# Filler products in TensorE's waits, router work moved, and silu tables loaded at another place, in a four-layer attention and expert kernel

**Profile.** The page is one execution under the profiler, slowest core; times in us unless marked ns, Lnnn a source line. Parts: engine busy times, 40 slices in busy tenths (PEclk is TensorE's granted clock), DMA queues, the critical chain, the costliest instruction groups (busy, mean ns, idle before and its releaser), DMA issues. The chain is left out here.

```text
span 363.7 us, 7001 instructions; the slowest of 8 cores (360.5 to 363.7 us)
## 1 busy us (share of the span) xinstructions
PE 313.5 (86%) x2452; PEld 251.8 (69%) x2452; DVE 259.8 (71%) x562; ACT 177.6 (49%) x392; POOL 167.0 (46%) x179
## 2 busy tenths in 40 slices
PE   8988999898995777959898888889987999877995
PEld 3657889886795545739798887546654565667994
DVE  3798887954588667855599994577777566359685
ACT  3576567533744365617765523135431364434631
POOL 1499441721225619011425945779543640125752
PEclk9999999998998788999999999899997799989999
DMA  7868406381000650015064000650000000530000
GB/s 172 281 204 216 105 2 236 85 155 54 1 2 1 180 226 0 3 58 205 19 218 157 1 2 0 205 187 3 3 0 2 0 2 2 211 138 2 1 2 29
DMA packets 12094, 30.60 MB, mean 84 GB/s; under 512 B 4118, under 2 KB 7963, under 8 KB 10140
## 3 DMA queue, kind: packets, MB, share of 16 engines
q1 hardware_dynamic: 12060, 30.16, 27.1%
HBM read 29.89 MB, written 0.26 MB: 83 GB/s over the span
## 5 line engine op out<-in xcount | busy, mean ns | idle before, releaser
L129 DVE TENSOR_TENSOR moe_wl<-moe_raw,moe_wh 128x768 fp32r<-128x768 f32 x39 | 42.3, 1092 | 11.9 <-ACT moe_wh L121 11.8
L121 ACT CAST moe_wh<-moe_raw 128x768 fp32r<-128x768 f32 x47 | 39.1, 838 | 6.3 <-PE L1moe_psY L2442 6.3
L1522 ACT ACTIVATE L_pT<-L_psE 128x1024 f32<-128x1024 f32 x20 | 20.5, 1025 | 37.8 <-PE L_psE L1486 37.8
L2373 POOL TENSOR_TENSOR L1moe_hl<-L1moe_hf,L1moe_hh 128x256 fp32r<-128x256 f32 (+1 forms) x24 | 20.2, 842 | 30.8 <-ACT L1moe_hh L2700 30.3
L1501 DVE TENSOR_REDUCE L_mxp<-L_psS 128x8 f32<-128x1024 f32 (+2 forms) x24 | 24.7, 1041 | 6.4 <-PE L_psS L1477 6.2
L546 POOL TENSOR_TENSOR moe_wl<-moe_raw,moe_wh 128x1024 fp32r<-128x1024 f32 x9 | 21.4, 2380 | 8.4 <-ACT moe_wh L536 7.7
L2426 PE MATMUL L1moe_psGU<-L1in_xh,moe_wh 128*128 128x256 f32 (+1 forms) x96 | 20.0, 290 | 4.2 <-issue 2.7
L129 POOL TENSOR_TENSOR moe_wl<-moe_raw,moe_wh 128x768 fp32r<-128x768 f32 x10 | 18.4, 1844 | 6.3 <-DVE L3moe_hl L2373 4.3
L536 POOL CAST moe_wh<-moe_raw 128x1024 fp32r<-128x1024 f32 x9 | 11.8, 1308 | 20.4 <-PE l_psY L703 19.7
L1344 POOL TENSOR_TENSOR L_kbh<-L_kh,mask 128x512 fp32r<-128x512 f32 x12 | 13.1, 1091 | 13.6 <-DVE L_kl L1337 13.1
L2426 PE MATMUL L1moe_psGU<-L1in_xh,moe_wl 128*128 128x256 f32 (+1 forms) x96 | 19.1, 280 | 0.0
(11 more groups left out here) (469 smaller groups left out, 1062.0 us busy)
## 6 DMA issues: line engine op xcount, KB each, us to landing
moe_raw<-in_L_pack SPq DMA_DIRECT2D x15, 1152.0 KB, 7.6
moe_raw<-in_L_attn SPq DMA_DIRECT2D x12, 512.0 KB, 7.5
moe_raw<-in_L_pack SPq DMA_DIRECT2D x2, 768.0 KB, 5.2
x<-in_x SPq DMA_DIRECT2D x1, 256.0 KB, 3.1
w_L1q<-in_L_xattn_Wq SPq DMA_DIRECT2D x1, 256.0 KB
w_L1d<-in_L_xattn_Wkv_dca SPq DMA_DIRECT2D x1, 256.0 KB
w_L1o<-in_L_xattn_Wo SPq DMA_DIRECT2D x1, 256.0 KB
w_L2q<-in_L_xattn_Wq SPq DMA_DIRECT2D x1, 256.0 KB
```

The source lines that it names most:

```text
L121: copy(self.c.wh[:, s], self.c.raw[:, s]).then_inc(self.s_hi, 1)
L129: ops.tensor_tensor(self.c.wl[:, s], self.c.raw[:, s], self.c.wh[:, s].bitcast(F32), ALU.subtract).then_inc(self.s_lo, 1)
L1522: nc.scalar.activation(pT[m % 2][:], psE[:], ACT.Exp, scale=SCALE).then_inc(s_ex, 1)
L2373: ops.tensor_tensor(hl[u % SETS][ch][0:rows, :], hf[m % NB][0:rows, :], hh[u % SETS][ch][0:rows, :].bitcast(F32), ALU.subtract).then_inc(s ...
```

**Old kernel.**

- time: 367.49 us, median of 2 (367.39 to 367.59)
- the profiled execution's own time: 365.44 us
- its span, slowest core: 363.7 us (cores 360.5 to 363.7)
- mean granted TensorE clock of a core: 0.942 to 0.962
- TensorE matmul busy: 313.5 us (86%)
- VectorE busy: 259.8 us (71%)
- ScalarE busy: 177.6 us (49%)
- GpSimd busy: 167.0 us (46%)

**Computes.**

```python
x = x + L0_xattn(layernorm(x), ctx)            # 16 heads of 128, key length 128
x = x + L0_ffn(layernorm(x))                   # 8 experts, top 2, width 128
x = x + L1_xattn(layernorm(x), ctx)            # 16 heads of 16, per-head norms, two key segments
x = x + L1_ffn(layernorm(x))                   # 16 experts, top 6, width 176
x = x + L2_xattn(layernorm(x), ctx, pos, pos)  # 32 heads of 8, rotated q and k
x = x + L2_ffn(layernorm(x))                   # int8 linear layer
x = x + L3_xattn(layernorm(x), ctx, pos, pos)  # as L2
x = x + L3_ffn(layernorm(x))                   # 16 experts, top 4, plus one shared expert, width 128

# an expert layer
logits = h @ gate_w.T
scores = softmax(logits)                       # L1; L0 takes a softmax of the top logits, L3 a sigmoid
                                               # (L3 ranks scores + bias and renormalizes)
y = sum over e of cw[:, e] * ((silu(h @ w_gate[e].T) * (h @ w_up[e].T)) @ w_down[e].T)
```

**Modification.**

- In L0's and L3's experts the exp of the logits is no longer ScalarE's: GpSimd computes e to the power of them (`pow`, base from a new constant tile `c.euler`, set by a memset). In L1's experts ScalarE keeps it.
- `silu_and_others` is loaded by hand at the end of L0's attention and of L2/L3's attention.
- In L0 and L3 the comparisons (`ranks`) are issued earlier on VectorE: in L0 after the first `hidden`, in L3 in unit 0. L3's low halves of units 0 and 1 go from GpSimd to VectorE.
- In L0 the value products for L1's attention come after `down(U - 3)` and the means of the weights after `down(U - 2)`, in other banks; ScalarE copies them at its end. Before, both stood ahead of `down(0)`.
- Filler products: 5 at the end of L0's and L1's experts; 8 ahead of the first `down` of L3; in L1's attention 2 before the first `pe_TM` and 10 in step 1; in L2/L3's attention 5, 3 and 5 in place of 2 in the `pe_TM` of steps 0, 1 and 8.

```diff
@@ -897,6 +898,7 @@
                 nc.vector.memset(c.mean_rows[:], 1.0 / DM).then_inc(s_nothing, 1)
+                nc.vector.memset(c.euler[:], 2.718281828459045).then_inc(s_nothing, 1)
                 dve.wait_ge(c.s_tokens, 16)
@@ -1007,6 +1009,7 @@
                         nc.scalar.copy(c.w_means[:, 0, :], means).then_inc(s_meansc, 1)
+                nc.scalar.preload_act_table_set("silu_and_others")
 
@@ -1504,7 +1507,7 @@
             wait(pe, s_kh if L1 else s_kl, made_tk[0])
-            c.pe_keep_clock(psT[:], 2)
+            c.pe_keep_clock(psT[:], 2 if L1 else {0: 5, 1: 3, 8: 5}.get(m, 2))
             wait(pe, s_mx, (m + 1) * ND)
@@ -1734,6 +1737,7 @@
                     pe_TQ(pe, 1)
+                    c.pe_keep_clock(nowhere, 2)
                 pe.wait_ge(s_sel, 1)
@@ -1741,6 +1745,8 @@
                         pe_O(pe, m - 1)
+                    if L1 and m == 1:
+                        c.pe_keep_clock(psO[:], 10)
                     pe_scores(pe, ms=m + 1 if ahead(m + 1) else None, me=m)
@@ -2053,6 +2059,8 @@
                 inp.act_exact(act, 0, tbank)
+                if not L1:
+                    nc.scalar.preload_act_table_set("silu_and_others")
 
@@ -2299,7 +2307,8 @@
 
-    POOL_LOWS = {"L0": range(3, 8), "L1": range(8), "L3": [0, 1, 2, 3, 12, 13, 14, 15, 16]}[name]
+    POOL_LOWS = {"L0": range(3, 8), "L1": range(8), "L3": [2, 3, 12, 13, 14, 15, 16]}[name]
+    soon = name in ("L0", "L3")
     following = NextAttention(c, after) if after else None
@@ -2336,7 +2345,8 @@
         s_wm, s_wmc = S("w_means_made"), S("w_means_copied")
-        wmeans = psY[1][:].rearrange("p b d -> p (b d)")
+        wmeans = psGU[2][:].rearrange("p b d -> p (b d)")
+        vbanks = psGU[0:B] if kn else psY[2:2 + B]
 
@@ -2449,8 +2459,6 @@
                             pe.wait_ge(s_lc, B)
-                        if after == "L1" and u == 1:
-                            pe.wait_ge(s_wmc, 1)
                         for t in range(B):
@@ -2467,22 +2475,31 @@
                     following.pe_K(pe, psY[3], 1)
-                    for b in range(B):
-                        following.pe_V(pe, psY[2 + b], b)
-                if after == "L1":
-                    pe.wait_ge(s_lc, B)
-                    for i, m in enumerate(("L2", "L3")):
-                        for k in range(KC):
-                            last = nc.tensor.matmul(wmeans[:, i * DM:(i + 1) * DM], c.mean_rows[:], c.w[m + "q"][:, k, :],
-                                                    start=k == 0, stop=k == KC - 1)
-                    last.then_inc(s_wm, 1)
+                    if not kn:
+                        for b in range(B):
+                            following.pe_V(pe, vbanks[b], b)
                 for u in range(U):
                     if u + LOOK < U:
                         gate_up(u + LOOK)
                     if early_kv and u == 2 // EX:
 
-                        pe.wait_ge(following.s_vc, B)
+                        pe.wait_ge(following.s_kc if kn else following.s_vc, B)
+                    if shared and u == 0:
+                        c.pe_keep_clock(psY[3][:].rearrange("p b d -> p (b d)"), 8)
                     down(u)
+                    if kn and u == U - 3:
+                        for b in range(B):
+                            pe.wait_ge(s_h, U - GU + b + 1)
+                            following.pe_V(pe, vbanks[b], b)
+                    if kn and u == U - 2:
+                        pe.wait_ge(s_h, U - 1)
+                        for i, m in enumerate(("L2", "L3")):
+                            for k in range(KC):
+                                last = nc.tensor.matmul(wmeans[:, i * DM:(i + 1) * DM], c.mean_rows[:], c.w[m + "q"][:, k, :],
+                                                        start=k == 0, stop=k == KC - 1)
+                        last.then_inc(s_wm, 1)
+                if after is not None:
+                    c.pe_keep_clock(psGU[(U * NCH - 1) % GU][:].rearrange("p b d -> p (b d)"), 5)
 
@@ -2545,35 +2562,10 @@
                 low_next()
-                dve.wait_ge(s_lc, B)
-                if not shared:
-                    link(v.tensor_reduce(col[:], lg[:], AX.X, ALU.max))
-                    v.tensor_tensor(tmp[:], lg[:], bc(col[:], 2, E), ALU.subtract).then_inc(s_d, 1)
-                if rt:
-                    rt.dve_reduce(dve)
-                for u in range(LOOK):
-                    low_next()
-                    hidden(u)
-                if rt:
-                    rt.dve_fill(dve)
-                if kn:
-                    kn.dve_means(dve)
-                dve.wait_ge(s_e, 1)
-                if shared:
-                    link(v.tensor_scalar(tmp[:], key[:], 1.0, None, ALU.add))
-                    link(v.reciprocal(val[:], tmp[:]))
-                    dve.wait_ge(c.s_late, c.n_late)
-                    link(v.tensor_tensor(key[:], val[:], bc(bias[:], 1, B), ALU.add))
-                else:
-                    if name == "L1":
-                        link(v.tensor_reduce(col[:], key[:], AX.X, ALU.add))
-                        link(v.reciprocal(col[:], col[:]))
-                        link(v.tensor_tensor(val[:], key[:], bc(col[:], 2, E), ALU.mult))
-                def gates():
+                def ranks(ranked):
 
 
                     dve.wait_ge(s_z, 1)
-                    ranked = key if shared else val if name == "L1" else lg
                     flat = ranked[:].rearrange("p b e -> p (b e)")
@@ -2589,6 +2581,32 @@
                     link(v.tensor_scalar(rank[:], rank[:], float(TOP), None, ALU.is_lt))
+
+                def softmax():
+
+                    dve.wait_ge(s_e, 1)
+                    link(v.tensor_reduce(col[:], key[:], AX.X, ALU.add))
+                    link(v.reciprocal(col[:], col[:]))
+                    link(v.tensor_tensor(val[:], key[:], bc(col[:], 2, E), ALU.mult))
+
+                def sigmoid():
+
+                    dve.wait_ge(s_e, 1)
+                    link(v.tensor_scalar(tmp[:], key[:], 1.0, None, ALU.add))
+                    link(v.reciprocal(val[:], tmp[:]))
+                    dve.wait_ge(c.s_late, c.n_late)
+                    link(v.tensor_tensor(key[:], val[:], bc(bias[:], 1, B), ALU.add))
+
+                def gates():
+
+                    if name == "L1":
+                        ranks(val)
+                    elif name == "L0":
+                        dve.wait_ge(s_e, 1)
+                        if not soon:
+                            ranks(lg)
+                    elif not soon:
+                        ranks(key)
                     vals = key if name == "L0" else val
@@ -2600,11 +2618,38 @@
 
+                dve.wait_ge(s_lc, B)
+                if not shared:
+                    link(v.tensor_reduce(col[:], lg[:], AX.X, ALU.max))
+                    v.tensor_tensor(tmp[:], lg[:], bc(col[:], 2, E), ALU.subtract).then_inc(s_d, 1)
+                elif soon:
+                    v.tensor_scalar(tmp[:], lg[:], -1.0, None, ALU.mult).then_inc(s_d, 1)
+                if not soon and rt:
+                    rt.dve_reduce(dve)
+                for u in range(LOOK):
+                    low_next()
+                    hidden(u)
+                    if soon and u == 0:
+                        if not shared:
+                            ranks(lg)
+                        if rt:
+                            rt.dve_reduce(dve)
+                if rt:
+                    rt.dve_fill(dve)
+                if kn:
+                    kn.dve_means(dve)
+                if shared:
+                    sigmoid()
+                elif name == "L1":
+                    softmax()
+
                 added = 0
                 for u in range(U):
                     low_next()
                     if u + LOOK < U:
                         hidden(u + LOOK)
+                    if soon and shared and u == 0:
+                        ranks(key)
                     if u == LAG:
@@ -2621,6 +2666,11 @@
                     inp.pool_rstd(pool, b)
+                flat = lambda a: a.rearrange("p b e -> p (b e)")
+                if soon:
+                    pool.wait_ge(s_d, 1)
+                    nc.gpsimd.tensor_tensor(flat(key[:]), c.euler[:, 0:B * E], flat(tmp[:]), ALU.pow).then_inc(s_e, 1)
+
                 def lows(u):
@@ -2672,10 +2722,10 @@
                     nc.scalar.copy(lg[:, ds(b, 1), :], logits[b].rearrange("p (a e) -> p a e", a=1)).then_inc(s_lc, 1)
-                if shared:
+                if not soon and shared:
                     act.wait_ge(s_lc, B)
                     nc.scalar.activation(key[:], lg[:], ACT.Exp, scale=-1.0).then_inc(s_e, 1)
-                else:
+                elif not soon:
                     act.wait_ge(s_d, 1)
@@ -2708,12 +2758,9 @@
                     rt.act_functions(act)
-                if early_kv:
+                if early_kv and not kn:
                     for b in range(B):
-                        following.act_V(act, psY[2 + b], b)
```

(9 more changed lines are left out.)

**After the run.** The changed kernel takes 353.7 us (median; 351.6 us the fastest) against 366.1 us for the kernel before in its runs beside it. Now and then some cores are granted a markedly lower clock throughout (one execution took 376.5 us for that); such executions are left out of every ratio. The forecast was 358.5 us with a range of 352.5 to 364.5.

The account below looks back on a forecast made before the run. Near stage borders short chains between engines, and TensorE's half clock after waits, bound the kernel. Terms 2.5 + 3.8 + 1.5 + 2.2 + 0.8 + 0.5 = 11.3 us, 9 kept: 358.5 us from 367.5, range 352.5 to 364.5.

Parts of the forecast that it names:

- the two mechanisms: Near stage borders: a shortened router path, and waits filled so that TensorE keeps its full clock; 11.3 us together.
- L0's value and mean products, moved from TensorE's packed stretch into its late waits, and the earlier comparisons save 2.5 us: L0's experts: about 4.4 us of products moved into the tail and earlier ranking leave VectorE as the limit; 2.5 us saved.
- In L3 the table load and exp take 1.3 us off the chain to the first down, eight fillers give 1.5 us, earlier comparisons 1 us: L3's experts: earlier table load 1.3 us, eight fillers keeping the clock 1.5 us, earlier ranks in units 2 to 4 1 us.
- The fall at 322 us: L3's experts, 322 to 324: clock at 0.50 with TensorE full; eight filler products were to keep the clock, worth 1.5 us.
- L1's attention gains 3.7 us: 1.5 at its start, 1.5 from ten fillers in a wait, 0.7 from small ones: Clock at 118 to 120: 1.5 us; ten fillers in the wait from 136 to 138: 1.5 us; smaller ones before: 0.7 us.
- In L2/L3's attention the fillers come after the clock has fallen, so 0.5 us: L2/L3's attention: fillers come only after the clock has fallen, so only 0.5 us was taken.
- The end of L1's experts gives 0.8 us: Border behind L1's experts: a clock gain of 0.8 us.
- Of 11.3 us some is lost, so 9 stay: Whole kernel: VectorE and ScalarE end some waits, so 9 of 11.3 us stay, 358.5 us from 367.5.
- The strongest way to the other side: late value products, fillers at half clock, a slow pow on GpSimd: Value products lengthen L0's tail 2 us, half-clock fillers delay real work 3 us, pow is slow; it ends at 369 us.
- the three that the forecast priced: Half-clock stretches at 118 to 120, behind L1's attention wait from 136 to 138, and at 322 to 324; 1.5 us each.

**Why the prediction was right, and where it was not.**

The forecast was 358.5 us, mainly because TensorE would wait less at the stage borders and keep its full clock there. It came to 353.7 us, inside the range, and the direction and the two mechanisms hold: an earlier router path, and waits filled so that the clock stays up. The main cause of the gain (12.4 us between the medians, 12.8 in the mean span of the cores) is that waits of TensorE were filled or removed, and with them stretches in which it ran at 1.2 GHz: they fell from 32 to 7 us per core, and the mean granted clock rose from 0.955 to 0.989. With all new filler products taken out of the changed kernel it took 360.7 us; with the fillers alone in the kernel before it took 360.4 us. So about half of the gain is the fillers' (over half of that in the attention of L2/L3). The other half is the router's earlier work in the expert stages, and by itself it is mostly not clock: without the new fillers TensorE still spends 29.4 us at 1.2 GHz. Compared on cores without a fall, L3's experts are 3.0 us shorter and L0's 1.6 us; the rest, estimated at some 8 us, is clock.

The Trainium skill describes this gate in "TensorE: Matmul & The Clock Gate", Part 1: 1.2 GHz after idleness and 2.4 GHz under load; its section "HAM oscillation — how this bites in real kernels" tells of a kernel in which a wait for data throttles TensorE, so that the next stretch of work starts at half clock, each time anew. The traces agree: with L3's exp back on ScalarE, TensorE waited 2.53 us ahead of its first down there, and the 2 us behind that (314.5 to 316.5) were granted 0.50.

Point by point:

- *L0's value and mean products, moved from TensorE's packed stretch into its late waits, and the earlier comparisons save 2.5 us.* Over-sized: the stage gained 1.6 us. With these products put back early the kernel took 354.0 us, ratio 0.9649 against 0.9652, and on cores without a fall the stage grew by 0.7 us. With the comparisons behind unit 1 again it grew by 1.1 us on such cores. So 4.4 us taken off a packed TensorE shorten the stage by little. That VectorE's chain is then the limit fits the larger worth of its comparisons, but wasn't tested by itself; nor was L0's early table load.
- *In L3 the table load and exp take 1.3 us off the chain to the first down, eight fillers give 1.5 us, earlier comparisons 1 us.* The sum (3.8) met the measured 4.1 us by luck, for its terms did not. The first silu and the first hidden product come 1.7 us earlier, and yet the first down starts at the same place as before (10.9 against 11.1 us into the stage). The forecast left out the low half that the down also needs: GpSimd, which made it, is in the pow for 5.44 us, so it was moved to VectorE, where it is ready only 0.1 us before the down starts. The fall at 322 us, which the eight fillers were to remove, was on two of the eight cores; the fillers alone gave 0.1 us in the kernel before, and in the changed kernel, where without them the fall is on all eight, they give 1.3 us. With the comparisons late again the stage took 51.4 us instead of 48.2, so they are worth 3.2 us and not 1, and 2.5 of that on cores where the clock never fell: TensorE no longer waits 2.1 us for a low half that VectorE makes behind the comparisons. With the exp and the table load back on ScalarE's path it also took 51.4 us, as 1.8 us of delay outlast the fillers and let the clock fall. The losses of the single parts (3.2, 3.1 and 1.3 us) add up to more than the gain of 4.1 us, so they can't be booked one by one.
- *L1's attention gains 3.7 us: 1.5 at its start, 1.5 from ten fillers in a wait, 0.7 from small ones.* Over-sized: 2.1 us. The ten fillers worked: the fall behind that wait was on seven of eight cores before and on none after. The fall at the start of the stage was on six cores and is gone too, but without the new fillers it is gone as well, so the five at the end of L0's experts are not what removed it. Each was priced too high: 6.3 us less at 1.2 GHz gave 2.1 us. And a third fall stayed, on all cores, at some 8 to 10 us into the stage: window 129 to 131 after is at 0.51. TensorE waits ahead of it 1.9 and 2.0 us for VectorE, and the two small fillers come at 130.0 us, when the clock has already fallen.
- *In L2/L3's attention the fillers come after the clock has fallen, so 0.5 us.* This is the worst miss: 3.5 us. I had placed step 8's fillers behind the start of the low stretch (276 to 287). The trace of before has two fillers in step 8 (272.7), then 1.04 us of waiting for the row maxima, and the clock falls 2 us behind that; after the change that wait is 0.39 us. With two fillers in step 8 the stage took 79.6 us in the mean over the cores instead of 78.2, with two in steps 0 and 1 it took 80.6.
- *The end of L1's experts gives 0.8 us.* Its five fillers lie ahead of one fall, 1 us into L2/3's attention: it was on two cores before, on all eight with the new fillers taken out, and on none where these five stayed and those of steps 0 and 1 were taken out. No run took these five out alone, so their worth isn't measured. L1's experts gained 1.1 us, which I hadn't counted: a fall near their start was on seven cores before and on one after, though no product was put there. With the fillers alone it was on one core, without the new fillers on two, so either part of the change suffices. Why is open.
- *Of 11.3 us some is lost, so 9 stay.* Nothing was lost in the whole. That the sum came near is in part luck: L1's attention and L0 gave 2.5 us less than forecast, L2/L3's attention 3.0 us more.
- *The strongest way to the other side: late value products, fillers at half clock, a slow pow on GpSimd.* The pow is slow (5.44 us for 128x32; ScalarE's exp took 0.23), yet VectorE waits only 0.6 us for it, as the gates are needed later. Its price is the low half that GpSimd can't make meanwhile.

**What to carry to other kernels.**

Look for what TensorE did in the few microseconds before each fall of the granted clock: the wait to fill or remove lies there, and a filler pays if it takes enough off that wait (here from 1.04 to 0.39 us, from 2.54 to 0.80, from 2.37 to 1.21); three products fewer, and the fall was back on half of the cores; a producer 1.8 us later, and it was back on all. Before filling a wait ask what ends it, since work that another engine does at a bad place in its order (here comparisons just ahead of the low halves that TensorE needs next) makes waits that fillers elsewhere can't reach. Judge such changes by stage and on all cores, because a fall that comes on half of the cores moves the slowest core, and a gain is only safe when it is gone from each. A fall read on the slowest core may be on few others (here one of the three that the forecast priced was on two cores of eight), and cores that differ only in their falls tell the clock's share from the rest. When work leaves an engine's path, look at what else the next step waits for: the table load left ScalarE's path here, and the first down started no earlier.

**What the runs showed of the hardware that was not expected.**

- The same program has stages of discrete lengths: 77.9, 80.4 and 82.4 us on the cores of one execution, by whether and how often the clock fell. These are the lengths of L2/L3's attention with two fillers in step 8, with 0, 6.8 and 13.6 us at 1.2 GHz: this stage lost about a third of the time that it spent at half clock.
- Nearly the same program can fall more often than before: L2/3's attention took 82.9 us without the new fillers and 81.7 before, with 14.5 and 11.5 us at 1.2 GHz, and only a table load at its end is new in it. Why is open.
- A switch of ScalarE's table cost 1.28 us and no more. With L3's exp back on ScalarE the exp ended at 307.76, the load ran from 307.77 to 309.05, and the silu began at 309.07. The Trainium skill's "ScalarE: Activation LUTs", section "What ACT_TABLE_LOAD costs", gives 1283 ns, which agrees, and a drain of about 1380 ns beside it, which this switch didn't have.
- VectorE's product that writes the gates (128x32) took 1.30 to 1.48 us on the eight cores before and 0.19 us after; with the comparisons late again it took 1.30 us. On the slowest core of before it ended with a product of GpSimd that ran over it. That this product held it up is not tested:

```profile
329.11 1.89 POOL L129 TENSOR_TENSOR moe_wl<-moe_raw,moe_wh 128x768 fp32r<-128x768 f32 x1
...
329.75 1.30 DVE L2600 TENSOR_TENSOR L3moe_cw<-L3moe_tmp,L3moe_col 128x32 f32<-128x32 f32 x1
```
